# Final expert-output gathers held until the previous tile's gathers have landed

## What was changed

Ahead of the gathers of each tile after the first, GpSimd now also waits until all four gathers of the tile below have landed (each landing adds 16 to the semaphore of its tile; TOPK is 4). The gathers, their order and their destinations are the same.

```diff
             if T:
                 pool.wait_ge(s["shared"], T + 1)
+                pool.wait_ge(s[f"fetched{T - 1}"], TOPK * 16)
             for k in range(TOPK - 1 if T < FETCH_FIRST else TOPK):
                 fetch(T, k, y_d)
```

## The program it belongs to

```python
def ffn(x, ...):                       # n = 2048 rows, E = 64 experts, F = 64, K = 4, S = 2, HS = 256
    flat = x.reshape(b * t, d)
    logits = flat @ router_w
    scores = softmax(logits)
    _, topk_idx = top_k(logits + router_bias, K)
    topk_scores = take_along_axis(scores, topk_idx); topk_scores /= topk_scores.sum(-1, keepdims=True)
    comb = zeros((n, E)).at[arange(n)[:, None], topk_idx].set(topk_scores)
    g = silu(einsum('nd,edf->nef', flat, wg))
    u = einsum('nd,edf->nef', flat, wu)
    routed = einsum('ne,nef,efd->nd', comb, g * u, wd)
    sg = silu(einsum('nd,sdh->nsh', flat, swg))
    su = einsum('nd,sdh->nsh', flat, swu)
    shared = einsum('nsh,shd->nd', sg * su, swd)
    return routed + shared

xn = layernorm(x)
out = x + attention(xn) + ffn(xn, ...)
```

## The kernel as it stood

| | |
|---|---|
| time, median of 3 runs (lowest, highest) | 373.0 us (372.83, 377.84) |
| profiled execution: its own time, its span | 374.29 us, 372.9 us |
| mean granted TensorE clock, share of full speed | 0.986 |
| busy: PE, DVE, ACT, POOL | 338.5, 250.4, 190.2, 260.0 us |
| chain that ended last: PE, POOL, DVE, issue, DMA, ACT | 49%, 15%, 14%, 9%, 6%, 6% |
| gathers of the last stage (line 1607) | 64, busy 63.1 us |

### Profiler output for the unedited kernel

How to read it: one execution, slowest core, us unless ns; L and a number is a source line. 1 busy time by engine, 2 the same in 40 slices (tenths; PEclk the granted TensorE clock), 3 DMA queues, 4 the chain that set the end, 5 groups by cost and what they waited for, 6 DMA issues and landing times.

```text
span 372.9 us, 8670 instructions
## 1 busy us (share of the span) xinstructions
PE 338.5 (91%) x2710; PEld 251.2 (67%) x2711; DVE 250.4 (67%) x717; ACT 190.2 (51%) x359; POOL 260.0 (70%) x522
## 2 busy tenths in 40 slices
PE   6888588998989878899999999999999999999981
PEld 3776355666656545469899999999985466555571
DVE  4888898989898986555555464444444476667785
ACT  2685668897888885454555455554533111110100
POOL 6567988888877877415555656877772777777774
PEclk9999989999999998999999999999999999999998
DMA  8950234455675745679987873478875344443443
GB/s 242 238 149 2 72 123 153 155 173 160 170 220 152 221 143 166 178 216 237 326 272 230 272 248 117 174 246 260 295 268 174 101 120 131 127 128 116 136 139 115
DMA packets 73036, 66.81 MB, mean 179 GB/s; under 512 B 9053, under 2 KB 68701, under 8 KB 72993
## 3 DMA queue, kind: packets, MB, share of 16 engines
q1 hardware_dynamic: 66433, 49.30, 44.3%
q0 software_dynamic: 6144, 16.79, 14.3%
q10 hardware_dynamic: 416, 0.18, 0.3%
HBM read 36.78 MB, written 29.23 MB: 177 GB/s over the span
## 4 chain that ended last, share of the span: by engine, by line
PE 49%; POOL 15%; DVE 14%; issue 9%; DMA 6%; ACT 6%; DVEq 0%; ACTq 0%
POOL wall L1607 15%; PE bank L651 13%; PE bank L676 8%; PE bank L625 5%; DMA y_d<-spare 4%; PE bank L516 4%; PE bank L541 4%; DVE xall L1093 3%; PE bank L418 3%; PE bank L590 3%; PE bank L437 3%; PE bank L492 2%; PE bank L524 2%; DVE xall L1087 1%; PE bank L459 1%
## 5 line engine op out<-in xcount | busy, mean ns | idle before, releaser
L1607 POOL DMA_INDIRECT wall<-y_d,y_row x64 | 63.1, 986 | 26.9 <-issue 18.9
L1501 POOL DMA_INDIRECT xs_d<-spare,slot_i x64 | 63.9, 998 | 18.1 <-issue 7.0
L651 PE MATMUL bank<-xall,spare 128*128 x508 | 64.2, 279 | 0.0
L1285 DVE TENSOR_TENSOR spare<-bank,spare 64x512 f32<-64x512 f32 (+1 forms) x64 | 44.1, 689 | 29.7 <-ACT spare L897 28.8
L651 PEld LDWEIGHTS bank<-xall,spare 128*128 128x128 f32 x508 | 59.4, 192 | 2.7 <-issue 0.6
L1520 POOL COPY spare<-wall 128x256 f32 x127 | 46.8, 402 | 18.7 <-PE bank L651 12.8
L590 PE MATMUL bank<-xnT,xall 128*128 128x512 f32 x128 | 57.3, 594 | 0.0
L909 ACT ACTIVATE spare<-bank 128x512 f32<-128x512 f32 (+1 forms) x62 | 33.7, 593 | 29.4 <-PE bank L676 20.0
L590 PEld LDWEIGHTS bank<-xnT,xall 128*128 128x128 f32 x128 | 24.1, 190 | 25.2 <-issue 24.4
L856 ACT ACTIVATE xall<-bank 128x512 f32<-128x512 f32 x64 | 36.5, 599 | 8.7 <-PE bank L492 5.7
L873 ACT ACTIVATE xall<-bank 128x512 f32<-128x512 f32 x16 | 9.5, 597 | 59.6 <-PE bank L590 59.6
(11 more groups left out here) (172 smaller groups left out, 639.9 us busy)
## 6 DMA issues: line engine op xcount, KB each, us to landing
y_d<-spare SPq DMA_DIRECT2D x31, 512.0 KB, 4.1
wall<-in_wg SPq DMA_DIRECT2D x16, 256.0 KB, 3.5
wall<-in_wu SPq DMA_DIRECT2D x16, 256.0 KB, 4.1
wdn<-in_wd SPq DMA_DIRECT2D x16, 256.0 KB, 4.5
spare<-xs_d SPq DMA_DIRECT2D x32, 128.0 KB, 2.7
small<-xs_d SPq DMA_DIRECT2D x32, 128.0 KB, 2.9
wall<-in_x SPq DMA_DIRECT2D x4, 512.0 KB, 5.8
base_d<-spare SPq DMA_DIRECT2D x16, 128.0 KB
```

The source lines that it names most:

```text
L651: ins = pe.matmul(up_bank_of(G)[:, j * P:(j + 1) * P], wcur[i % NW][:, c * 2 * F:(c + 1) * 2 * F], x_half[c][:, bass.ds(o, P)], start=c == ...
L1285: ins = dve.tensor_tensor(hT[G % 2][half, 0:n], up_bank_of(G)[F:P, 0:n], sg[0:F, 0:n], ALU.mult)
L1501: pool.indirect_dma_start(out=xs_d, out_offset=bass.IndirectOffsetOnAxis(ap=slot_i[:, T, k:k + 1], axis=0), in_=x_n[b][:, t, :], in_offset ...
L1607: pool.indirect_dma_start(out=yk[:, T, k, :], out_offset=None, in_=of, in_offset=bass.IndirectOffsetOnAxis(ap=y_row[:, T, k:k + 1], axis=0 ...
```

## Forecast, written ahead of the run

GpSimd's own row of gathers was taken to bound the end; 15 tile boundaries at about 1.7 us each add 25.5 us, giving 399 us, range 394 to 404, with 0.95 for slower by over 2%.

## Measured

New time over old: 1.0943, so slower.

| | before | after |
|---|---|---|
| time, median of 10 runs each | 373.58 us | 409.06 us |
| ratio after/before, 95% interval | | 1.0943 (1.0907 to 1.0979) |
| span of the profiled execution | 372.9 us | 404.6 us |
| start of the first and of the last gather | 286.60, 367.74 us | 283.87, 399.63 us |
| mean granted TensorE clock | 0.986 | 0.947 |

The kernel became 9.4% slower, 35.5 us by the medians, where 399 us (394 to 404) was forecast. Some executions of any kernel here are a few per cent slower than its others; the medians hold all runs and the ratios leave those out, so a ratio is not exactly the quotient of its two medians. In the profiled pair the row of gathers grew from 81.1 to 115.8 us between the starts of its first and last gather, 34.6 us more; it began 2.7 us earlier, so the span grew by 31.7 us.

The account below looks back on a forecast made before the run.

Parts of the forecast that it names:

- the row of gathers is the path and nothing else hides the loss: GpSimd's gathers from 299 to 367.7 us set the end, so waits added there lengthen the kernel, 25.5 us in all.
- a gather lands about 2.8 us after its start: At each tile boundary the next gather starts only after the landing, 2.8 us instead of 1.25 us: 1.55 us each.
- the next gather starts at once or after 0.30 us of issue: Behind each awaited landing, a boundary costs 1.55 us, or 1.85 us if the issue follows the release.
- the wait already there, on TensorE's hidden unit: Ahead of a tile's gathers, the shared expert's condition is met about 8 us early and stays met, adding no second delay.
- the bracket of the forecast: Cost of the added wait at each of 15 tile boundaries: 1.55 to 1.85 us, taken at about 1.7 us.
- the slack of VectorE and TensorE: Slack of 8 us gone after some five tiles; then VectorE waits for landings, TensorE goes from 5.16 to about 6.9 us a unit.
- The way out that was named: Drained queue makes each of 64 gathers 0.4 us cheaper, ending at about 373 us; a time within 2% got 0.04.

## Afterwards

### Why the prediction had the path right and the price of a wait wrong

The main cause of the slowdown: at each of 15 tile boundaries GpSimd, whose row of gathers sets the end, now stands from the end of one gather until its data have landed and then needs 0.74 us to start the next. There the start of a gather follows the one before at 3.5 us instead of 1.25 us. Of the 2.31 us that a boundary adds, about 1.8 us are the landing and a restart of 0.26 us, and 0.48 us come from the form of the wait. Between its first and last gather the row grew by 34.6 us in the trace, and the time went from 373.58 to 409.06 us. Two kernels in which such a wait was always met by the time GpSimd reached it (one on the gathers two tiles below, one placed two gathers later) took 374.3 and 374.4 us, beside 374.9 us for the kernel before in the same session. So what costs is the standing and the restart behind it; waits that are met cost nothing that shows.

Point by point:

- That the row of gathers is the path and nothing else hides the loss: right. Before, the chain of waits was gathers and 0.30 us of issue from 295.4 us up to the last landing. With the wait at odd tiles only, 8 waits lengthened the row by 18.3 us, 2.28 us each, near the 2.31 us of the 15.
- That a gather lands about 2.8 us after its start and the wait exposes this less the 1.25 us of the ordinary step: right in kind and nearly in size; the awaited landing came 2.7 to 2.8 us after the start at most boundaries, 3.16 us at one. The Trainium skill, page "Perfetto Trace Analysis", section "DMA Instruction — SWDGE (GPSIMD)", says that the profiled end of such an instruction is the end of its writing descriptors and not of the data's moving. The trace agrees, with 0.95 us busy and the landing 2.7 us after the start (the gather at 339.31 us).
- That the next gather starts at once or after 0.30 us of issue, hence 1.55 to 1.85 us a boundary and 25.5 us in all: this is the step that failed. The restart took 0.74 us. The prediction also held that the wait already there, on TensorE's hidden unit, was met about 8 us early and so added no delay. It was met early, but it counts all the same: with a second wait ahead of the same gather, the later one became an instruction of its own in GpSimd's sequencer (15 of them in the trace, 17 ns each), and the gather came 0.70 us behind it. With the two waits parted, each ahead of a gather of its own, the semaphore instruction was gone, the restart took 0.26 us, and the kernel took 400.2 us, 1.070 times the kernel before (1.061 to 1.079). The forecast of 399 us on 373 us is a ratio of 1.070 too. In that run the row of gathers was 27.3 us longer than before the change, 1.82 us a boundary, inside the bracket of the forecast; the other 7.3 us of the 34.6 are, but for 0.1 us, 15 times 0.48 us. In the other direction, a second wait beside a single one brought the semaphore instruction and the 0.70 us back, and the kernel went from 384.6 to 391.2 us, its row of gathers from 90.3 to 98.3 us.
- The Trainium skill, page "Perfetto Trace Analysis", section "Identifying Dependency Chains", says that instructions waiting on several engines "may have EventSemaphore instructions inserted prior to the instruction with additional wait conditions". This trace agrees, with 15 of them in the changed kernel and none where each gather had one wait. The Trainium skill, same page, section "DMA Instruction — SWDGE (GPSIMD)", draws the instruction as decoded and pushed into a wait queue before its semaphores are met. An instruction that carries its own wait would then have its decoding behind it when it is released, which fits 0.26 us against 0.70 us behind the semaphore instruction; the runs show those two times, and not what GpSimd does within them, so this reason is not shown.
- That the slack of VectorE and TensorE, some 8 us, would be used up after about five tiles and then save nothing: right for VectorE, whose first wait for a landing came with tile 5. For TensorE the picture was wrong in form: it was forecast to slow to 6.9 us a unit, but it kept 5.16 us a unit until its last hidden unit ended at 352.3 us, made two more projections up to 355.9 us, and then stood 18.5 us in one piece, during which its granted clock fell to half. Neither is on the path: its last work ended 16 us before the last landing.
- The way out that was named, gathers made cheaper by a drained queue, did not occur: the median gather took 946 ns before and after. The 0.4 us a gather that it would have needed was read from no row.
- About the rest of the miss: the trace pair shows 34.6 us between first and last gather, or 31.7 us of span since this row happened to begin 2.7 us earlier, and the medians show 35.5 us. The start of that row differs by up to 3.3 us from run to run (283.9 to 287.2 us in the profiles taken), so the medians, not one pair, give the size. Against the 25.5 us that were forecast, the 35.5 us are then 7.3 us for the form of the wait, 1.8 us for landings and restarts a little longer than assumed, and 0.9 us between the trace pair and the medians.

What stays open: whether the restart would be short if the two waits stood in the other order, so that the wait met long ago were the separate instruction and the landing's wait were carried by the gather. It was not tried.

### What to carry to other kernels

Where an engine issues DMAs back to back and sets the end, as GpSimd did here, price a wait on its own previous landing as the time to the landing less the ordinary step, plus a restart (here 2.76 - 1.25 + 0.74 = 2.25 us). The same wait was free where it stood so many issues later that the landing fell inside work already going on: here two gathers later, where the landing came after 2.73 us and the second gather was busy from 2.50 to 3.45 us. When pricing an added wait, look at whether the instruction behind it already has one, even one met long ago. Here that put a semaphore instruction into GpSimd's sequencer, and a release through it took 0.74 us where a wait of the gather's own took 0.26 us; met in time, both forms were free.

### What the runs showed of the hardware that was not expected

- An indirect DMA on GpSimd started 0.26 us after the landing that it waited for when it carried the wait itself, and 0.74 us after it when a separate semaphore instruction of 17 ns stood ahead of it. Neither followed the length of the stand: 0.26 us was seen with idle times ahead of the gather of mostly 0.7 to 0.9 us and of 2.1 us (restart included), 0.74 us with 1.3 and with 2.5 us. Two releases stood out, one of 1.24 us in the first form and one of 2.34 us in the second; their cause is open.
- The separate semaphore instruction was hidden entirely where its wait was met on arrival: 14 of them left all gaps at 0.30 us.
- TensorE's granted clock was 0.50 in the stretch from 360 to 370 us, in which it did nothing, and still 0.57 in the next 10 us; the 16 matmuls that started at 374.44 us took 5.72 us instead of 3.62 us, at a mean granted clock of 0.64.
